# Regrouping routed tokens and re-slotting attention in a routed-experts plus segment-attention kernel

### What does this kernel compute?

```python
xn = layernorm(x)
# attention: xi = xn.reshape(4, 4, 512, 256)[:, :, 0::4]; softmax(q k / sqrt(16), causal) v, w_out
# experts: e = argmax(xn @ router_w.T + router_b)
#          y = relu(relu(xn @ w1[e] + b1[e]) @ w2[e] + b2[e])
x = x + attention(xn) + experts(xn)
```

### What does the change do?

Six edits, all in `build` and its constants, with the host's tables made to match.

- Within a stretch each expert's rows are grouped: tokens that attention touches (one in four) stand in the middle of the pair's joint layout as the expert's first tiles, all others behind them. The ranks, the row bases and the tables now cover 64 groups (two an expert); padding lies elsewhere, is written ahead of the x loads of segments 5 to 15, and GpSimd's first row scatter waits for it.
- The accumulating transfers of attention are six, issued behind the scatters of pairs 30, 32, 34, 39, 44 and 46.
- Segments 12 to 15 are routed in batches of one segment, not two; from slot 8 on a batch is ranked and placed in the slot in which it was one-hot coded, not the next.
- Attention begins in slot 1 (quarters 0 and 1), slot 2 takes 2 and 3, slots 3 to 15 take 4 to 16, quarter 17 stands between the last slot's parts, the gap has 18 and 19, and the pairs 20 to 67.
- In a pair the transposes of x and of attention's probabilities follow each other; ScalarE evicts both before its exponentials.
- The weights of pair 0 are loaded before the wait for the last rows.

```diff
-SHARE = NTOK + 2 * P
+LOW = NTOK // R
+MID = LOW * (R - 1) + 2 * P
+SHARE = 2 * LOW + MID
-BATCHES = [(0,), (1,)] + [(k, k + 1) for k in range(2, NSEG, 2)]
+ROOTS = [(0,), (1,)] + [(k, k + 1) for k in range(2, NSEG, 2)]
+BATCHES = [(0,), (1,)] + [(k, k + 1) for k in range(2, 12, 2)] + [(k,) for k in range(12, NSEG)]
+SOON = 8
+EARLY = 10
-QUARTERS = {s: [s - 2] for s in range(1, NSEG)}
-GAP = list(range(14, 18))
-QUARTERS.update({NSEG + n: [18 + n] for n in range(NPAIR)})
-TAIL = [66, 67]
+QUARTERS = {s: [s + 1] for s in range(3, NSEG)}
+QUARTERS.update({1: [-1, 0, 1], 2: [2, 3]})
+LAST_RANKS = 17
+GAP = [18, 19]
+QUARTERS.update({NSEG + n: [20 + n] for n in range(NPAIR)})
+ADDED_AT = {30: (0, 4), 32: (4, 8), 34: (8, 11), 39: (11, 14), 44: (14, 15), 46: (15, 16)}
...
         def _(pool):
...
+            pool.wait_ge(pads_out, 32)
             for b, batch in enumerate(BATCHES):
...
+            def add(i0, i1):
+                pool.wait_ge(att_done, i1)
+                pool.dma_start(att_rows[:, i0:i1, :], att[:, i0:i1, :], accum_op=ALU.add).then_inc(added, 16)
...
+                if n in ADDED_AT:
+                    add(*ADDED_AT[n])
             for s in range(NB):
                 pool.wait_ge(scattered[s], 32 * (NPAIR // NB))
-            pool.wait_ge(att_done, NSEG - 1)
-            pool.dma_start(att_rows[:, 0:NSEG - 1, :], att[:, 0:NSEG - 1, :], accum_op=ALU.add).then_inc(added, 16)
-            pool.wait_ge(att_done, NSEG)
-            pool.dma_start(att_rows[:, NSEG - 1:NSEG, :], att[:, NSEG - 1:NSEG, :], accum_op=ALU.add)\
-                .then_inc(added, 16)
-            pool.wait_ge(added, 32)
+            pool.wait_ge(added, 16 * len(ADDED_AT))
...
         def _(pe):
...
             logits_back(NSEG - 1)
+            turn(LAST_RANKS)
+            begin(LAST_RANKS)
             ranks(len(BATCHES) - 1)
             totals()
+            step_on(LAST_RANKS)
             tables()
             for a in GAP:
-                turn(a)
-                step_on(a)
+                quarter(a)
             pe.wait_ge(b1_done, 1)
             for n in range(NPAIR):
-                quarters = QUARTERS.get(NSEG + n, [])
+                a = QUARTERS[NSEG + n][0]
                 turn_x2(n)
+                turn(a)
                 if n >= 1:
                     outputs(n - 1)
-                for a in quarters:
-                    turn(a)
+                begin(a)
                 hidden(n)
-                for a in quarters:
-                    step_on(a)
+                step_on(a)
             outputs(NPAIR - 1)
-            for a in TAIL:
-                turn(a)
-                step_on(a)
```

More of the change, by code:

```diff
@@ L62, in build @@
         iota = sb("iota", [P, 3 * E])
+        iota2_i = sb("iota2_i", [P, 2 * E], I32)
+        iota2 = sb("iota2", [P, 2 * E])
         rank = sb("rank", [P, E], BF16)
@@ L108, in build @@
         pos_i = sb("pos_i", [P, T], I32)
[L110 to L117, removed]
-        full = sb("full", [P, E])
-        ohte = sb("ohte", [P, 3 * E])
[L120 to L128, removed]
+        tot = sb("tot", [P, 2, E])
+        cnt_i = sb("cnt_i", [P, 2, E], I32)
+        til_i = sb("til_i", [P, 2, E], I32)
+        til = sb("til", [P, 2, E])
+        cum = sb("cum", [P, 2 * E])
+        offs = sb("offs", [P, 2 * E])
+        past = sb("past", [P, 2 * E])
+        tv0 = sb("tv0", [P, 1])
+        tv = sb("tv", [P, 1])
+        ohv = sb("ohv", [P, 2 * E])
+        full = sb("full", [P, E])
+        down = sb("down", [P, E])
+        first_row = sb("first_row", [P, E])
+        skip = sb("skip", [P, 2, E])
+        local = sb("local", [P, 2, E])
+        signed = sb("signed", [P, 2, E])
+        facts = sb("facts", [P, 4, 2, E])
+        facts2 = sb("facts2", [P, 4, 2 * E])
+        tile_of = sb("tile_of", [P, 4])
+        ohte = sb("ohte", [P, 3 * E])
         shift = sb("shift", [2, P])
@@ L210, in build @@
         pos_done = sem("pos_done")
+        rows_early = [sem(f"rows_early{u}") for u in range(4)]
         rows_out = [sem(f"rows_out{u}") for u in range(4)]
@@ L260, in build, with late_ranks, soon_ranks @@
         batch_of = {k: b for b, batch in enumerate(BATCHES) for k in batch}
-        begins_at = {batch[0]: b for b, batch in enumerate(BATCHES)}
         ends_at = {batch[-1]: b for b, batch in enumerate(BATCHES)}
+        root_of = {k: g for g, group in enumerate(ROOTS) for k in group}
+        roots_at = {group[0]: g for g, group in enumerate(ROOTS)}
+        def late_ranks(s):
+            return ends_at[s - 2] if s - 2 in ends_at and 2 < s and s - 1 < SOON else None
+        def soon_ranks(s):
+            return ends_at[s - 1] if s - 1 in ends_at and s >= SOON else None
         def head(j, m):
@@ L291, in _ @@
             sp.dma_start(w_out_s[:, :, :], w_out).then_inc(w_attn_in, 16)
-            for k in range(4, NSEG):
+            load_x(4)
+            sp.wait_ge(pool_set, POOL_PAD)
+            for fill in (rows_share[:, LOW:LOW + P, :], rows_share[:, LOW + MID - P:LOW + MID, :]):
+                sp.dma_start(fill.rearrange("g p c -> p g c"), pad[:, None, :].broadcast_to([P, E // 2, ROW]))\
+                    .then_inc(pads_out, 16)
+            for k in range(5, NSEG):
                 load_x(k)
[L295 to L298, removed]
             sp.wait_ge(meta_done, 1)
-            for u in range(4):
-                sp.wait_ge(rows_out[u], 16 * (T // 4))
-            sp.wait_ge(pads_out, 32)
             def table(of, j, top):
@@ L309, in table, with weights @@
                 return values[1]
+            def weights(n):
+                s = n % NB
+                for t in range(2):
+                    e = experts_of[n % 2 * 2 + t]
+                    sp.dma_start(w1_now[:, s, t, :], w1[bass.ds(e, 1)].rearrange("a p n -> (a p) n"))\
+                        .then_inc(w_now_in[s], 16)
+                    sp.dma_start(w2_now[t * HID:(t + 1) * HID, s, :],
+                                 w2[bass.ds(e, 1)].rearrange("a p n -> (a p) n")).then_inc(w_now_in[s], 16)
             for n in range(NPAIR):
@@ L317, in _ @@
                     sp.wait_ge(y_psum, n - NB + 1)
+                if n == 0:
+                    for u in range(4):
+                        sp.wait_ge(rows_early[u], 16 * EARLY)
+                    weights(n)
+                    for u in range(4):
+                        sp.wait_ge(rows_out[u], 16 * (NSEG - EARLY))
                 for t in range(2):
@@ L320, in _ @@
                     sp.dma_start(xg[:, s, t, :], rows[bass.ds(start, P), :]).then_inc(x2_in[s], 16)
[L321 to L326, removed]
+                if n:
+                    weights(n)
         @block.gpsimd
@@ L355, in _ @@
             step(pool.tensor_scalar(rank[:, :], iota[:, 0:E], -1.0, float(E), ALU.mult, ALU.add))
+            step(pool.memset(v[:, :, :, :, :], 0.0))
             pool.wait_ge(const_in, 16 * 7)
-            step(pool.tensor_copy(ebase_b[:, :], ebase_f[:, :]))
-            step(pool.tensor_copy(facts[:, 2, :], experts_s[:, 0, :]))
+            step(pool.tensor_copy(ebase_b[:, :, :], ebase_f[:, :, :]))
+            for u in range(2):
+                step(pool.tensor_copy(facts[:, 2, u, :], experts_s[:, 0, :]))
+                step(pool.tensor_copy(facts[:, 3, u, :], iota[:, 0:E]))
             step(pool.iota(xin[:, :, :, D + 2].bitcast(I32), [[P * R, NSEG], [1, R]], base=0, channel_multiplier=R))
@@ L489, in route @@
                     dve.wait_ge(rank_psum, b - 1)
-                dve.tensor_tensor(oh[:, u, 1:n + 1, :], rank[:, None, :].broadcast_to([P, n, E]),
-                                  first[:, 0:n, None].broadcast_to([P, n, E]), ALU.is_equal).then_inc(oh_done, 1)
+                ns = n // R
+                dve.tensor_tensor(oh[:, u, 1:n + 1, :].rearrange("p (r s) e -> p r s e", s=ns),
+                                  rank[:, None, None, :].broadcast_to([P, R, ns, E]),
+                                  first[:, 0:n].rearrange("p (s r) -> p r s", r=R)[:, :, :, None]
+                                  .broadcast_to([P, R, ns, E]), ALU.is_equal).then_inc(oh_done, 1)
                 dve.wait_ge(oh_done, b + 1)
@@ L494, in route @@
                     dve.wait_ge(rank_psum, b)
-                with nc.allow_low_precision(reason="counts of at most 64, which bf16 holds exactly"):
-                    dve.reduce_sum(oh[:, 1 - u, 0, :], oh[:, u, 0:n + 1, :].rearrange("p t e -> p e t"), AX.X)\
+                behind = R * len(BATCHES[b + 1]) + 1 if b + 1 < len(BATCHES) else 1
+                with nc.allow_low_precision(reason="counts of at most 48, which bf16 holds exactly"):
+                    dve.reduce_sum(oh[:, 1 - u, 0, :], oh[:, u, 0:ns + 1, :].rearrange("p t e -> p e t"), AX.X)
+                    dve.reduce_sum(oh[:, 1 - u, behind, :], oh[:, u, ns + 1:n + 2, :].rearrange("p t e -> p e t"), AX.X)\
                         .then_inc(acc_done, 1)
@@ L530, in metadata, with both @@
```

(188 more changed lines are left out.)

81 lines of the change are left out of this document (37 added, 44 removed).

### What did one profiled run look like?

One profiled execution on the slowest core, in us unless ns is written; L12 is line 12 of the kernel. 1 busy time (PEld: TensorE's weight loads), 2 busy tenths in 40 slices (PEclk: granted clock), 3 DMA queues, 4 the chain that ended last, 5 costly groups with the idle time before them and its releaser, 6 DMA issues.

```text
span 393.2 us, 9669 instructions
## 1 busy us (share of the span) xinstructions
PE 310.0 (79%) x2803; PEld 225.1 (57%) x2803; DVE 234.0 (60%) x1066; ACT 243.3 (62%) x837; POOL 181.3 (46%) x244
## 2 busy tenths in 40 slices
PE   0576789868872969999999999999999999998200
PEld 0454577646651647676766666676767676765100
DVE  4667888898947444666655666656466665555100
ACT  3337687889870356768677667676676767777000
POOL 4540344665567601454444445444545444455520
PEclk9989676998986679999999999999999999999855
DMA  6999931222222334666555555655556555540094
GB/s 185 351 358 318 270 96 66 99 84 82 76 95 102 110 102 124 189 180 182 163 145 159 155 159 165 180 155 167 162 155 190 148 156 169 152 117 0 2 143 71
DMA packets 59073, 58.82 MB, mean 150 GB/s; under 512 B 9498, under 2 KB 54663, under 8 KB 59020
## 3 DMA queue, kind: packets, MB, share of 16 engines
q1 hardware_dynamic: 49260, 39.19, 35.5%
q0 software_dynamic: 9760, 19.00, 15.7%
HBM read 34.93 MB, written 27.41 MB: 159 GB/s over the span
## 4 chain that ended last, share of the span: by engine, by line
PE 48%; DVE 17%; ACT 15%; issue 11%; POOL 2%; DMA 2%; SPq 0%; DVEq 0%; POOLq 0%; ACTq 0%
PE S L981 8%; DVE probs L606 5%; PE S L989 5%; PE B L959 4%; ACT probsT L773 4%; PE B L1002 4%; ACT probs L764 4%; PE B L1014 4%; PE Y L939 4%; ACT xn L716 4%; PE X L924 3%; PE B L962 3%; PE X L914 3%; PE X L850 2%; DVE st L435 2%
## 5 line engine op out<-in xcount | busy, mean ns | idle before, releaser
L412 POOL DMA_INDIRECT out<-xin,sidx x96 | 94.4, 983 | 119.1 <-DVE xin L582 98.6
L764 ACT ACTIVATE probs<-probs,nmax 128x128 f32<-128x128 f32 x256 | 100.1, 395 | 36.2 <-DVE nmax L606 36.1
L396 POOL DMA_INDIRECT rows<-xin,pos_i x64 | 62.0, 968 | 57.6 <-DVE pos_i L510 40.5
L606 DVE CUSTOM_DVE_ANT_0 probs<-S,causal 128x128 f32<-128x128 f32 x256 | 58.5, 284 | 27.7 <-PE S L981 27.5
L739 ACT ACTIVATE xT<-X 128x512 f32<-128x512 f32 x48 | 28.7, 597 | 37.7 <-PE X L914 37.6
L764 ACT ACTIVATION_READ_ACCUMULATOR probs<-probs,nmax 128x1 f32 x256 | 49.2, 192 | 0.0
L981 PE MATMUL S<-kblk,qT 32*128 32x256 f32 x256 | 37.5, 411 | 12.2 <-ACT qT L753 12.0
L989 PE MATMUL S<-ident,probs 128*128 128x128 f32 x256 | 44.9, 302 | 0.9 <-ACT probs L764 0.9
L989 PEld LDWEIGHTS S<-ident,probs 128*128 128x128 f32 x256 | 30.1, 151 | 18.0 <-issue 15.9
L773 ACT ACTIVATE probsT<-S 128x512 f32<-128x512 f32 x64 | 37.4, 584 | 2.1 <-PE S L989 2.0
L573 DVE TENSOR_SCALAR xin<-xin 128x256 f32<-128x256 f32 x96 | 36.1, 417 | 0.0
(11 more groups left out here) (146 smaller groups left out, 519.3 us busy)
## 6 DMA issues: line engine op xcount, KB each, us to landing
xin<-rows SPq DMA_DIRECT2D x96, 129.5 KB, 2.4
xin<-in_w SPq DMA_DIRECT2D x192, 64.0 KB
xin<-in_x SPq DMA_DIRECT2D x16, 512.0 KB, 8.7
rows<-pad SPq DMA_DIRECT2D x2, 2072.0 KB, 21.0
out<-att POOLq DMA_DIRECT2D x1, 1920.0 KB, 14.4
out<-xin,sidx POOLq DMA_INDIRECT x96, 3.0
rows<-xin,pos_i POOLq DMA_INDIRECT x64, 2.6
w_in_s<-in_w_in SPq DMA_DIRECT2D x1, 768.0 KB, 4.8
```

Source lines behind the costliest of these rows:

```text
L396: pool.indirect_dma_start(out=rows[:, :], out_offset=bass.IndirectOffsetOnAxis(ap=pos_i[:, n:n + 1], axis=0), in_=xin[:, k, r, :], in_offs ...
L412: pool.indirect_dma_start(out=out_rows[:, :], out_offset=bass.IndirectOffsetOnAxis(ap=sidx[:, s, t:t + 1], axis=0), in_=yb[:, s, t, :], in ...
L606: last = dve.tensor_tensor_reduce(probs[:, 4 * j + m, :], S[j][:, m * P:(m + 1) * P], causal[:, :], 1.0, HIGH, ALU.add, ALU.min, nmax[:, h ...
L764: last = act.activation(probs[:, 4 * j + m, :], probs[:, 4 * j + m, :], ACT.Exp, scale=-1.0, bias=nmax[:, h:h + 1], accum_out=psum[:, i % ...
```

### How long did it take before?

| | us or share |
|---|---|
| median of 3 runs | 393.56 |
| the profiled execution's own time | 395.02 |
| its span | 393.2 |
| PE / PEld busy | 310.0 (79%) / 225.1 (57%) |
| DVE / ACT / POOL busy | 234.0 (60%) / 243.3 (62%) / 181.3 (46%) |
| mean granted TensorE clock | 0.91 |

### Faster or slower?

Run time went down by 6.4%.

The changed kernel takes 368.23 us, the median of 4 runs (367.79 to 368.43). Its ratio to the kernel before is 0.9356, 95% interval 0.9321 to 0.9391: about 25 us less. The span of its profiled execution is 366.4 us against 393.2; PE is busy 301.5 us (82%), DVE 238.6 (65%), ACT 240.9 (66%), POOL 185.8 (51%), and the mean granted clock is 0.93.

What follows compares the result with a forecast made beforehand. TensorE was taken to bound the pairs; VectorE, TensorE and ScalarE, all near full, the slots; attention's add alone the end. Sum: 393.6 - 22 + 3 - 2 - 3, about 369 us, 8 times in 10 between 360 and 378.

Steps and rivals of the forecast that it cites:

- The end: After the last output scatter: taking attention's adds away gives minus 22 us, GpSimd's issuing of adds at pairs 44 and 46 about plus 3.
- The side-by-side transposes: In the pairs: placing the transposes next to each other changes nothing, since TensorE stays full either way.
- Two full quarters give way to empty ones: In the pairs: two quarters of about 2.2 us of TensorE become nearly empty, minus 3 us, as GpSimd's pace hides some.
- Gap minus 6 to 9, slots plus 6, net minus 2: Gap: rows out 6 to 9 us sooner, two quarters instead of four; slots: three more quarters, two more batches, about plus 6.
- The way to a slower kernel: Slots: padding starves slots 2 to 5 and added quarters lengthen theirs, over 26 us together, some 398 us; slower by over 1%: 0.02.

### Why the prediction came near, and which of its steps failed

The time came out at 368.2 us where 369 was forecast, but that it came so near is luck: two steps were off by several microseconds in opposite ways. The measured gain of 6.4% has two main causes. Attention's adds left the end: with them put back behind the last scatter the kernel took 381.97 us, ratio 0.9663 against 0.9356, some 12 us. And the new order inside a pair shortened every pair: four pairs fell from 18.34 to 17.24 us, and the order alone, put into the kernel before, brought the same 17.24 us and a ratio of 0.9632, some 14 us. A smaller cause is attention's earlier start, some 5 us (373.74 us, ratio 0.9493, with the old start put back). Each was measured with the other edits as they stood, so the three need not add up to the whole.

- *The end: minus 22 for taking the adds away, plus 3 for GpSimd's issuing.* The mechanism was right, the term too large. From the last scatter's start to the end of the span were 24.6 us before and 7.9 after, a gain of 16.7. The 22.5 us counted on ran from the last scatter's landing to the end of the span and were read as issuing and moving the two transfers; some 5 us of that lie behind the last landing in either kernel (5.2 us, and an estimated 5.8). The Trainium skill, "Runtime: NRT & Kernel Launch", section "The ~15µs preamble/postamble breakdown", lists about 5 us of barriers and resets behind a kernel; the trace agrees in size and does not show what the 5 us are made of. GpSimd's price was 2.3 us (last scatter at 356.15 us with the adds behind, 358.48 with them beside), near the 3 forecast.
- *The side-by-side transposes: nothing, since TensorE stays full either way.* This step failed, by 11.1 us over pairs 0 to 42. TensorE was busy 57.55 of 60 us, but busy is not the shortest time for the same work. The four transposes of probabilities advance TensorE by 0.59 us behind the experts' outputs, where they stood, and by 0.44 behind x's transposes, where they stand now. It is the neighbour that counts, and not transposing as such, for x's own four take 0.44 us behind matmuls with weights of 128 rows too; why the outputs, with weights of 64 rows, are the dearer neighbour no run here shows. The Trainium skill, "TensorE: Matmul & The Clock Gate", section "Part 4: PE-mode transpose", has about 275 ns for one transpose of 128x128 bf16 in a kernel; x's here, in float32, take 276 ns in both kernels. The rest is mainly the wait for the queries, which fell from 0.68 to 0.15 us in four pairs and which the order on TensorE and on ScalarE sets. TensorE's order put back alone cost some 9 us (18.14 us for four pairs), ScalarE's alone some 6 (17.92). Together that is more than the whole, since either brings the wait for the queries back.
- *Two full quarters give way to empty ones: minus 3.* Near: the last five pairs, from 42 to 47, took 20.39 us before and 17.77 after, 2.6 less. With attention's old start put back they took 19.34 us.
- *Gap minus 6 to 9, slots plus 6, net minus 2.* The gap shrank by 8.15 us, the slots grew by 8.5, net plus 0.35. The rows did come out sooner after the totals (last scatter 7.7 us behind them, 14.0 before), but that is not what shortened the gap: with routing's batches in twos again it was 12.4 us, the gap took 18.7 us instead of 18.1, and the time was the same, 367.47 us. The gap is shorter by the quarters taken out of it: with attention's old start it took 24.4 us, against 26.25 in the kernel before. The slots' time was lost early: the transposes of slot 3 began at 43.98 us instead of 34.70, and from there to slot 15 took 74.6 us instead of 76.3. Slots 1 and 2 are those that got the three added quarters, so that an added quarter lengthens its slot fits; the two added batches cost some 1.5 us (from slot 12 to the totals 29.7 us, against 28.2 in the kernel before and with the batches in twos). With attention's old start 4.4 of the 8.5 us remained: slot 3 began at 31.43 us, but VectorE then stood 6.7 us for a segment of x whose load is issued behind the padding. What the slots would take with the old start and the padding late no run shows.
- *The way to a slower kernel: padding ahead of the x loads and GpSimd's wait for it starve slots 2 to 5, and each added quarter lengthens its slot.* The kernel did not become slower, but the starving is real and hidden: the first load of x behind the padding landed 19.9 us after its issue, just before VectorE came to it, and with attention's old start VectorE stood 6.7 us for it. In the changed kernel attention's early quarters fill that time, so VectorE's wait for x stays at 4.7 us (4.8 before). The two threats were added up where they overlap. GpSimd stood 20.5 us for the padding before its first scatter. The sum named for this case, 26 us on top of 369, is 395 and not 398.

In sum, minus 24 was forecast. The spans show plus 0.35 for slots and gap, minus 13.7 for the pairs, plus 3.3 at GpSimd and minus 16.7 at the end: minus 26.8.

### What carries over to other kernels?

An engine that reads 96% busy can still get faster by order alone: look at how far a group advances the engine behind each neighbour it has in the trace, and place it behind the cheap one. An engine with slack can still set the pace by the order in which it hands over its results. Work that needs only part of the results (here one token in four) can move off the end if that part is made first; what the end then gives is the time to the last transfer's landing, not to the end of the span. Work placed where an engine waits for a load costs less than its own length; here attention's early quarters hid a load that came late. When the sum fits, check its terms one by one; here two errors of several microseconds hid each other.

### What did the hardware show that was not expected?

By the chain of waits, at full granted clock, four transposes of 128x128 float32 hold TensorE for 0.44 us behind other transposes and behind matmuls whose weights have 128 rows, but for 0.59 us behind matmuls whose weights have 64 rows (the outputs) or 32 (the scores). No run varied the rows alone, so the cause is open. The accumulating transfers of 0.4 to 0.5 MB beside the pairs left TensorE's cadence at 17.24 us for four pairs, the same as without them, though the DMA engines' share in the slices of the adds reaches 0.9. An accumulating add of 128 KB alone needs GpSimd for about 1 us, but issued right behind one of 1,920 KB it lands 14.1 us after its issue.
